# Column-tiled last layer, row sums accumulated in SBUF, and a new order of groups

## The edit

ScalarE's accumulators are columns of `sums` in SBUF, and no longer a PSUM bank (`acc`) that was copied to `sums` at the end of a quarter. The last layer's matmuls are split over four column tiles of 32, each with a quarter of the span's rows and the weight column repeated over 32 columns; the output leaves from four partitions. `ORDER` and the order of gathers are new: column groups go from 59 to 63, VectorE-summed groups from 8 to 4, ScalarE's 52 and GpSimd's 9 stay.

```diff
@@ -84,15 +84,15 @@
 
 
 ORDER = [
-    "h12 h13 h14 t6-7 30C 25A 10A h15 t3-5 28A 8C 31C 6C 3A 7A r3 t0-2 27A 4A 24C 0C 5C r2 11A 1C t8-11 r2 2A 26C "
-    "19C 22A 12C r2 23A 16C 14C r1 17C 13A 21C 9C r3 +t10-15 29C 20C 15C +30C 18A",
-    "r3 t8-9 31C 23A 17C 19C r2 26C 22A 10A 29C 28A r1 f0 13A 11A z0 25A 15D 18A r2 3A r2 t0-7 27A 2A r1 12C 6C r1 "
-    "5C 16C 20C 0C r2 4A 8C 7A r1 21C 9C 14C 24C s1.15 r6 +t15 +t8-14 1C",
-    "23A 29C 31C r2 19C 22A 30C 25A r1 f1 10A z1 18A 21D 26C r2 11A 17C a0.3 s2.21 a0.2 t0-7 3A 2A 9C r2 16D 13A 6C "
-    "5C 14C r2 27A 0C 1C 28A r3 +t11-15 4A 7A 15D r2 12P +23A +22A 8C s2.15 a0.0 s2.16 a0.1 24D +30C 20P",
-    "s2.24 b0 t5-10 25A 31C 11A 17C r2 19C 26P 21D 13A f2 z2 28A 18A 29P r4 t0-4 5P 9C 8C 2A 12P r2 0C 3A c0 1C 14P "
-    "7A 6C r2 24P 10A 15P 27A r1 a1.2 a1.0 s3.21 a1.1 16D 4A 20D",
-    "a1.3 e3 y3 s3.16 s3.20 b1 d2 f3 z3 c1 a2.0 a2.1 a2.2 a2.3 b2 c2",
+    "h12 h13 h14 h15 t0 2A t1-3 31C 24A 30C 3C 1C r2 0C 28A t4-7 r2 10A 27A 8C 9A 25C r2 6C 7C 11A 4A r3 t8-11 22A "
+    "5C 15C 20A 29C r2 17C 16C 12C 21C r1 13A 14C 18C r3 +t11-15 23A 26A 19C",
+    "30C r3 t7-10 26A 23A 17C r1 29C 19C f0 11A z0 28A 13A 10A r4 t3-6 31C 21C 15C 18C r2 8C 25C 4A t0-2 r2 9A 2A "
+    "3C r1 24A 22A 27A r1 12C 14C 16C 7C 20A r2 5C 1C r1 +t9-15 6C 0C",
+    "r1 26A 22A 31C r3 t6-8 23A 29C 19C 17C 13A r2 11A f1 t3-5 30C z1 10A 18D 8C r4 6C 21C 15C 24A r3 t0-2 2A 16C "
+    "14D 7C 25C s2.18 r2 a0.1 +t14-15 9A 12C 27A 5C 1C r3 20A 4A 0C 3C a0.3 +t7-13 28A",
+    "23A 22A 31C r2 26A 10A 13A r1 11A 17C 28A 29P r2 25D 21P s2.14 24A a0.2 a0.0 t0-6 16P 19C 7P 8C f2 z2 s3.25 b0 "
+    "3P 27A 12P 6C 4A r3 c0 9A 5P 30C 1C 18P r3 2A 15P 0C 14D 20A",
+    "r2 a1.2 a1.0 s3.14 a1.1 a1.3 e3 y3 b1 f3 z3 d2 a2.0 a2.1 a2.2 a2.3 c1 b2 c2",
 ]
 
 
@@ -172,10 +172,10 @@
 
 W_ORDER = [g for part, g in MAINS if part == 0]
 GATHERS = [
-    [6, 7, 4, 5, 3, 0, 1, 2, 8, 9, 10, 11],
-    [10, 11, 12, 13, 14, 15, 8, 9, 4, 5, 6, 7, 0, 1, 2, 3],
-    [15, 8, 9, 10, 11, 12, 13, 14, 4, 5, 6, 7, 0, 1, 2, 3],
-    [11, 12, 13, 14, 15, 8, 9, 10, 5, 6, 7, 4, 0, 1, 2, 3],
+    [0, 1, 2, 3, 4, 5, 6, 7, 8, 9, 10, 11],
+    [11, 12, 13, 14, 15, 7, 8, 9, 10, 4, 5, 6, 3, 0, 1, 2],
+    [9, 10, 11, 12, 13, 14, 15, 8, 6, 7, 4, 5, 3, 0, 1, 2],
+    [14, 15, 7, 8, 9, 10, 11, 12, 13, 4, 5, 6, 0, 1, 2, 3],
 ]
 
 
@@ -288,7 +288,7 @@
         b2 = sb("b2", [P, H2 // P])
         h1 = sb("h1", [P, H1 // P, 2 * PB])
         h2 = sb("h2", [P, H2 // P, 2 * PB])
-        y = sb("y", [1, B])
+        y = sb("y", [P, B // 4])
         row_no = sb("row_no", [HOT_P, HOT_PER], I32)
         row_cast = sb("row_cast", [HOT_P, HOT_PER])
         hot_ids = sb("hot_ids", [P, len(HOT_FIELDS)], I32)
@@ -300,7 +300,7 @@
 
         left = ctx.enter_context(nc.psum_tensor("left", [P, LEFT_BUFS, 2 * BANK], F32))
         zsum = ctx.enter_context(nc.psum_tensor("zsum", [P, BANK], F32))
-        acc = ctx.enter_context(nc.psum_tensor("acc", [P, BANK], F32))
+        spread_more = ctx.enter_context(nc.psum_tensor("spread_more", [P, BANK], F32))
 
         ids_loaded = sem("ids_loaded")
         hot_ids_loaded = sem("hot_ids_loaded")
@@ -322,7 +322,6 @@
         left_taken = sem("left_taken")
         reduce_done = sem("reduce_done")
         act_added = sem("act_added")
-        act_summed = sem("act_summed")
         dve_summed = sem("dve_summed")
         pool_halved = sem("pool_halved")
         pool_summed = sem("pool_summed")
@@ -331,6 +330,10 @@
         z_done = sem("z_done")
         y_stored = sem("y_stored")
 
+        def quarter(span):
+
+            return slice(span.start // 4, span.stop // 4)
+
         def cols(part):
             return slice(PB * part, PB * part + PB)
 
@@ -339,7 +342,7 @@
 
         def spread(i):
 
-            return (zsum, acc)[i // 4][:HOT_P, PB * (i % 4):PB * (i % 4) + PB]
+            return (zsum, spread_more)[i // 4][:HOT_P, PB * (i % 4):PB * (i % 4) + PB]
 
         def zsums(pair):
             return zsum[:, 2 * PB * pair:2 * PB * pair + 2 * PB]
@@ -391,7 +394,7 @@
                 sp.dma_start(dst[:], a[name]).then_inc(mlp_loaded, 16)
             for i, span in enumerate(SPANS):
                 sp.wait_ge(left_taken, SLOT["l3", i] + 1)
-                sp.dma_start(a["out"][span, :].rearrange("b o -> o b"), y[:, span]).then_inc(y_stored, 16)
+                sp.dma_start(a["out"][span, :].rearrange("(q b) o -> q (b o)", q=4), y[::32, quarter(span)]).then_inc(y_stored, 16)
             sp.wait_ge(y_stored, 16 * len(SPANS))
 
         @block.gpsimd
@@ -446,22 +449,16 @@
             act.wait_ge(sums_zero, 1)
             act.wait_ge(hot_made, len(HOT_FIELDS))
             for part in range(PARTS):
-                if part:
-                    act.wait_ge(act_summed, part)
+                if part >= 2:
+                    act.wait_ge(folded, part - 1)
                 for j, g in enumerate(g for p, g in GOES["A"] if p == part):
                     act.wait_ge(left_taken, SLOT["main", part, g] + 1)
                     for e in range(16):
                         half, i, o = e // 8, e // 2 % 4, e % 2
                         k = 64 * i + 32 * half + 2 * PLACE[g][1] + o
                         p = prod_act[:, (NACT * part + j) % ACT_BUFS, e, :]
-                        op = act.activation(p, p, ACT.Copy, accum_out=acc[:, k:k + 1])
+                        op = act.activation(p, p, ACT.Copy, accum_out=sums[:, part % 2, k:k + 1])
                     op.then_inc(act_added, 1)
-                if part >= 2:
-                    act.wait_ge(folded, part - 1)
-                act.wait_ge(act_added, NACT * (part + 1))
-                act.activation(sums[:, part % 2, :2 * P].rearrange("p (k r) -> p k r", r=32)[:, :, :2 * NACT],
-                               acc[:, :2 * P].rearrange("p (k r) -> p k r", r=32)[:, :, :2 * NACT],
-                               ACT.Copy).then_inc(act_summed, 1)
 
         @block.vector
         def _(dve):
@@ -551,7 +548,7 @@
             def take_l3(item):
                 _, i = item
                 n = SPANS[i].stop - SPANS[i].start
-                dve.tensor_copy(y[:, SPANS[i]], slot(item)[0:1, :n]).then_inc(left_taken, 1)
+                dve.tensor_copy(y[:, quarter(SPANS[i])], slot(item)[:, :n // 4]).then_inc(left_taken, 1)
 
             def sum_rows(part, g):
                 if DVE_SUMS[0] == (part, g):
@@ -678,7 +675,7 @@
                 mm.then_inc(reduce_done, 1)
 
             def fold(part):
-                pe.wait_ge(act_summed, part + 1)
+                pe.wait_ge(act_added, NACT * (part + 1))
                 if count(DVE_SUMS, part):
                     pe.wait_ge(dve_summed, count(DVE_SUMS, part))
                 if count(GOES["P"], part):
@@ -742,8 +739,10 @@
                 n = SPANS[i].stop - SPANS[i].start
                 pe.wait_ge(left_taken, SLOT["l2", i] + 1)
                 for k in range(H2 // P):
-                    mm = pe.matmul(slot(item)[0:1, :n], w3[:, k:k + 1], h2[:, k, :n],
-                                   start=(k == 0), stop=(k == H2 // P - 1))
+                    for q in range(4):
+                        mm = pe.matmul(slot(item)[32 * q:32 * q + 32, :n // 4], w3[:, k:k + 1].to_broadcast([P, 32]),
+                                       h2[:, k, n // 4 * q:n // 4 * q + n // 4],
+                                       start=(k == 0), stop=(k == H2 // P - 1), tile_position=(0, 32 * q))
                 mm.then_inc(left_done, 1)
 
             spread_ids()
```

## What the kernel has to compute

```python
e = jnp.stack([tbl_0[ids[:, 0]], ..., tbl_31[ids[:, 31]]], axis=1)   # 512 x 32 x 64
xi, xj = e[:, idx_i, :], e[:, idx_j, :]                               # the 496 pairs i < j
z = jnp.sum(jnp.einsum('bpd,pde->bpe', xi, W) * xj, axis=-1)          # W: 496 x 64 x 64
h = jnp.concatenate([z, dense_ctx], axis=1)                           # 512 x 512
h = jnp.maximum(h @ W_top1 + b_top1, 0.0)                             # 512
h = jnp.maximum(h @ W_top2 + b_top2, 0.0)                             # 256
y = h @ W_top3                                                        # 512 x 1, all float32
```

## Baseline

| | before |
|---|---|
| time, median of 3 | 206.35 us |
| profiled execution, its time / span | 205.72 us / 203.9 us |
| TensorE matmul busy | 193.4 us (95%) |
| VectorE busy | 189.3 us (93%) |
| ScalarE busy | 174.2 us (85%) |
| GpSimd busy | 143.6 us (70%) |
| granted TensorE clock | 1.00 |

### Its profile

How to read it: one execution, slowest core, us unless ns; L and a number is a source line. 1 busy time by engine, 2 the same in 40 slices (tenths; PEclk the granted TensorE clock), 3 DMA queues, 4 the chain that set the end, 5 groups by cost and what they waited for, 6 DMA issues and landing times.

```text
span 203.9 us, 6804 instructions
## 1 busy us (share of the span) xinstructions
PE 193.4 (95%) x2136; PEld 129.4 (63%) x2136; DVE 189.3 (93%) x245; ACT 174.2 (85%) x1669; POOL 143.6 (70%) x181
## 2 busy tenths in 40 slices
PE   2789889999999999999999999999999999999994
PEld 2776737567877534868674776745776545557793
DVE  4896989899999999999999999999999999999972
ACT  0000999999999999999999999999999999999930
POOL 3777777777777777777777746778788789879300
PEclk9999999999999999999999999999999999999999
DMA  5999879871111111111111111111010100000000
GB/s 137 344 377 356 267 264 339 261 266 32 31 26 29 27 26 31 29 26 32 29 32 27 29 21 20 28 31 26 8 29 8 27 16 2 3 0 3 3 0 0
DMA packets 11066, 16.54 MB, mean 81 GB/s; under 512 B 3716, under 2 KB 3719, under 8 KB 10903
## 3 DMA queue, kind: packets, MB, share of 16 engines
q1 hardware_dynamic: 7190, 12.17, 17.5%
q0 software_dynamic: 3840, 3.94, 9.8%
HBM read 16.10 MB, written 0.00 MB: 79 GB/s over the span
## 4 chain that ended last, share of the span: by engine, by line
PE 57%; ACT 20%; POOL 7%; DMA 7%; issue 4%; DVE 4%; SPq 0%; DVEq 0%
PE left L650 20%; ACT prod_act L457 19%; PE left L660 14%; PE zsum L674 8%; POOL rows L408 7%; DMA rows<-tbl_dram,ids 6%; PE left L726 6%; PE left L736 4%; DVE prod_act L511 2%; PE left L640 2%; DVE prod_col L533 1%; PE zsum L700 1%; DMA ids<-ids_dram 1%; PE left L745 1%; PE left L720 1%
## 5 line engine op out<-in xcount | busy, mean ns | idle before, releaser
L457 ACT ACTIVATE prod_act<-prod_act 128x64 f32<-128x64 f32 x832 | 171.2, 678 | 0.4 <-DVE prod_act L511 0.3
L457 ACT ACTIVATION_READ_ACCUMULATOR prod_act<-prod_act 128x1 f32 x832 | 169.5, 588 | 0.0
L408 POOL DMA_INDIRECT rows<-tbl_dram,ids x120 | 113.6, 947 | 41.2 <-issue 25.7
L650 PE MATMUL left<-w,xt 64*128 64x512 f32 x276 | 69.3, 610 | 0.6 <-DVE prod_act L511 0.5
L660 PEld LDWEIGHTS left<-xt,w 64*128 64x128 f32 x944 | 57.5, 188 | 15.1 <-issue 7.7
L511 DVE TENSOR_TENSOR prod_act<-left,rows 128x1024 f32<-128x1024 f32 x52 | 62.4, 1216 | 3.5 <-DMA rows<-tbl_dram,ids 1.9
L533 DVE TENSOR_TENSOR prod_col<-left,xt 128x1024 f32<-128x1024 f32 (+3 forms) x75 | 63.6, 874 | 0.9 <-PE left L660 0.8
L660 PE MATMUL left<-xt,w 64*128 64x128 f32 x944 | 60.1, 275 | 0.1
L650 PEld LDWEIGHTS left<-w,xt 64*128 64x128 f32 x276 | 22.9, 186 | 20.2 <-issue 10.4
L674 PE MATMUL zsum<-prod_col,selector 128*32 128x256 f32 x472 | 31.3, 385 | 0.0
L420 POOL TENSOR_TENSOR prod_pool<-prod_pool 128x512 f32<-128x512 f32 (+4 forms) x45 | 27.4, 609 | 4.5 <-DVE prod_pool L511 1.6
(11 more groups left out here) (42 smaller groups left out, 81.8 us busy)
## 6 DMA issues: line engine op xcount, KB each, us to landing
w<-pair_w_dram SPq DMA_DIRECT2D x32, 256.0 KB, 5.7
rows<-tbl_dram,ids POOLq DMA_INDIRECT x120, 2.5
z<-tbl_dram SPq DMA_DIRECT2D x4, 256.0 KB, 3.5
w<-tbl_dram SPq DMA_DIRECT2D x4, 256.0 KB, 5.2
w<-w_top_dram SPq DMA_DIRECT2D x1, 1024.0 KB
w<-w_top_dram SPq DMA_DIRECT2D x1, 512.0 KB
dense<-dense_t_dram SPq DMA_DIRECT2D x16, 2.0 KB
ids<-ids_dram SPq DMA_DIRECT2D x1, 64.0 KB, 2.3
```

The lines of the kernel that those rows point to most:

```text
L408: pool.indirect_dma_start(out=rows[:, part % ROW_BUFS, n, h, :], out_offset=None, in_=a[f"tbl_{f}"], in_offset=bass.IndirectOffsetOnAxis(a ...
L457: op = act.activation(p, p, ACT.Copy, accum_out=acc[:, k:k + 1])
L650: mm = pe.matmul(slot(item)[:, BANK * half:BANK * half + BANK], xt[own, part % 2, n, :], w[own, g, :, :], start=True, stop=True)
```

## Timing with the edit

The edit cost 13.7% of the run time.

| | before | after |
|---|---|---|
| time, median of 10 | 206.09 us | 234.32 us (233.85 to 235.86) |
| ratio to before, 95% interval | | 1.137 [1.133, 1.141] |
| span of the profiled execution | 203.9 us | 232.5 us |
| TensorE matmul busy | 193.4 us (95%) | 202.7 us (87%) |
| VectorE busy | 189.3 us (93%) | 185.6 us (80%) |

What follows compares the result with a forecast made beforehand. The prediction took TensorE to bound the kernel from 109 us to the end; 1.2 us more TensorE work against 1.4 us earlier start and about 1 us fewer VectorE waits gave roughly 1.3 us off, 205.0 us, range 202.3 to 208.5 us.

Steps and rivals of the forecast that it cites:

- ScalarE's pace will be the same with the sums in SBUF: On ScalarE's row sums: instruction count per group unchanged, so the pace was expected to stay at 3.3 us a group.
- the chain leave ScalarE at 109 us: The chain was said to lie on ScalarE from 69 us, then on TensorE from 109 us to the end.
- The way to slower: On ScalarE: accumulator writes to SBUF cost 832 pairs 10 ns more each, 8 us, near 212 us; slower over 2%: 0.11.
- Drains and copies: On ScalarE: four copies of the sums go, 0.7 us a quarter with drain and refill, near 3 us in all.
- TensorE's +1.2 us: On TensorE: 1.8 us more from four groups in column form, less the third quarter's smaller fold, about +1.2 us.
- VectorE's saving: On VectorE: four reductions go, 4.8 us, with about 2 us paid back; about 1 us of waits on it go.
- VectorE over 95% busy to the end: Before the change, VectorE was said to stay over 95% busy while the chain lies on TensorE, 109 us to the end.
- The last layer: At the kernel's end: final matmuls become more but narrower, around 0.5 us each time, moving by a few tenths at most.

## Review

### Why the prediction was wrong

**Main cause: the step "ScalarE's pace will be the same with the sums in SBUF" failed.** A row sum is a pair of instructions, an ACTIVATE and the read of its accumulator. The pair takes 0.2387 us with the sum written to SBUF and 0.2059 us with it written to PSUM. Over 832 pairs that is 27.2 us, on an engine that before the change had waited for others only 0.3 us from its first group to its last. The prediction saw the chain leave ScalarE at 109 us, but off the chain ScalarE had almost nothing to spare. Before, its last copy of the sums ended at 195.37 us, and the last fold, which needs that copy, began to load its weights at 195.65 us (timeline before: start us, length us, what):

```profile
195.02 0.35 ACT L462 ACTIVATE sums<-acc 128x208 f32<-128x208 f32 x1
195.65 0.53 PEld L700 LDWEIGHTS zsum<-ident,sums 128*128 128x128 f32 x4
```

With the accumulators put back into PSUM and all else of the change kept, the kernel took 207.28 us against 206.37; with only the sums moved to SBUF in the kernel before, it took 232.49 us. Neither the sharing of the tile nor the elementwise output's place matters: in an SBUF tile that no other engine touches the pace was 0.2393 us, and with the elementwise output sent to PSUM and the sums in SBUF it was 0.2388 us and the time still 233.86 us.

The Trainium skill, in "ScalarE: Activation LUTs", section "Step-by-step: what each stage is for", says "ScE→PSUM is faster than ScE→SBUF". The traces agree as far as the record goes: with the sums in SBUF, the ACTIVATE's record is 206 ns with its output in PSUM and 244 ns with it in SBUF. But the pace moved only with the accumulator's destination.

**The way to slower was named, but mis-sized.** The prediction gave accumulator writes that cost 10 ns more a pair as its strongest way to a slower kernel, 8 us and 212 us. The mechanism was this one; the term was 32.7 ns a pair, over three times as much. A change of 5 ns a pair is already 4 us, 2% of the time, and that should have set the chance and the range.

**Drains and copies: right in sign, too large.** The forecast was 0.7 us for each of the four copies of the sums with its drain and refill, near 3 us. With the sums in an SBUF tile of their own and the copies kept, a copy with the gaps around it took 0.43 to 0.49 us on ScalarE, 1.8 us in all. With this the sum nearly closes: 27.2 - 1.8 = 25.4 us, and ScalarE's work ended at 220.4 us where it had ended at 195.4 us, 25.0 us later. The other 3.6 us of span came behind that end.

**What lies behind ScalarE's end was left out.** The new order puts the last span's early first-layer matmuls (`d2`) behind the last fold (`f3`); before, they ran ahead of it while ScalarE finished (chain of waits before: start us, length us, what):

```profile
194.13 1.79 PE left L710 x16
195.92 0.45 PE zsum L700 x4
```

With PSUM accumulators and the new order they stand behind the fold, on the chain, with 1.79 us, and from ScalarE's end to the end of the span it is 9.9 us, where it was 8.5 us before: 1.4 us more. In the changed kernel these matmuls took 3.41 us and the fold ahead of them 1.23 us; TensorE had worked 0.39 us in the 5.4 us before and its granted clock was 0.50 here (1.2 GHz). So ScalarE's delay cost another (3.41 - 1.79) + (1.23 - 0.71) = 2.1 us.

**TensorE's +1.2 us as the term that decides: wrong.** The prediction had TensorE set the end from 109 us on and added 1.2 us of matmul work to it. With the new order and PSUM accumulators, the chain lies on ScalarE from 29 us to 195.6 us, so that sum was not on it (TensorE's busy time there was 195.2 us against 193.4 before). VectorE's saving (four reductions fewer) was real but bought nothing for the same reason: 185.0 us busy in that run, against 189.3 before. The prediction also had VectorE over 95% busy to the end; by stretches it was 97 to 100% busy from 30 to 188 us, but 66% behind that.

**The last layer: right in size, not in all parts.** The prediction had it move by a few tenths of a us at most. The final matmuls went from 0.61 to 0.37 us and their copy from 0.28 to 0.19 us. But the record of the last store's instruction grew from 0.23 to 0.50 us, and from the end of that copy to the end of the span there are now 2.0 us and not 1.5. All that is new but the sums' place was together worth a ratio of 1.005 [1.001, 1.009], so a little slower (207.28 us against 206.37), where 1.3 us off had been forecast for the whole change, the dropped copies included.

### What to carry to other kernels

Where one engine runs hundreds of small equal instructions back to back, price a change of their operands per instruction before anything else. Here 33 ns on 832 pairs outweighed four copies of 0.35 us more than ten times over. On ScalarE, let the accumulators of many short rows (64 elements here) go to PSUM and bring them over in one copy, as long as a bank is free. Test such a move by itself, not together with a new order.

### What the runs showed of the hardware

- A 64-element ACTIVATE with an accumulator read takes 0.206 us a pair when the sum goes to PSUM and 0.239 us when it goes to SBUF, in both orders of work. With the sum in SBUF it is 0.239 us whether the elementwise output goes to SBUF or to PSUM; with the sum in PSUM, the output went to SBUF alone. What inside the engine makes the difference wasn't measured.
- With the sum in SBUF, the elementwise output to PSUM made the ACTIVATE's record 38 ns shorter (206 against 244 ns) and the pace no better. With the sum in PSUM the record's mean was 678 ns at the faster pace. So the length of a pipelined record doesn't tell the pace; the distance of the starts, over a long stretch, does.
- The instruction that stores 128 floats from four partitions had a record of 0.50 us, from one partition 0.23 to 0.26 us.
